# Attention scores in two float32r parts, two heads stacked in the array's rows, the mask added by matmul, and outputs normalised through memory

### Which function is being tuned?

```python
# x (8, 512, 256), ctx_512 (8, 1601, 128), H = 16 heads of D = 16
def _L0_xattn_ref(x, cross_input, ...):
    q = _heads(x @ Wq + bq); k = _heads(x @ Wk + bk); v = _heads(x @ Wv + bv)
    att = jnp.einsum('bhqd,bhkd->bhqk', q, k) * scale
    att = jnp.where(causal[None, None], att, -jnp.inf)
    y = jnp.einsum('bhqk,bhkd->bhqd', jax.nn.softmax(att, axis=-1), v)
    qc = _heads(x @ Wcq + bcq)
    kc = _heads(cross_input @ Wck + bck); vc = _heads(cross_input @ Wcv + bcv)
    attc = jnp.einsum('bhqd,bhkd->bhqk', qc, kc) * scale
    y = y + jnp.einsum('bhqk,bhkd->bhqd', jax.nn.softmax(attc, axis=-1), vc)
    return y.transpose(0, 2, 1, 3).reshape(x.shape[0], T, C) @ Wp + bp

x = x + _L0_xattn_ref(_layernorm(x), ctx_512, ...)
# then a gated recurrence over the 8 batch entries, on 512 rows at a time:
#   c = sigmoid(x@wf.T + c@uf.T + bf) * c + sigmoid(x@wi.T + c@ui.T + bi) * tanh(x@wc.T + c@uc.T + bc)
x = x + tanh(_layernorm(x) @ wo.T + c_final @ uo.T + bo)
```

### What does the change do?

Queries and keys are cut into two float32r parts (one activation and one VectorE operation per piece; GpSimd no longer takes part), and a score has 48 rows: three products of parts. Two heads lie in rows 0 to 63 and 64 to 127, and their two matmuls stand one behind the other and write two PSUM banks. One exp and one semaphore step serve two heads. A unit of maxima now holds two heads and two of the three rotating banks; VectorE takes both in one reduce where the banks are neighbours and in two where they are not. The causal mask is added in PSUM by four further matmuls per diagonal block. The three transposes of a step are gone: VectorE inverts the whole 128x512 output, four rows of it go to device memory and come back spread over 16 rows each, and GpSimd multiplies. Loads of the operands keep their bytes and number.

```diff
-PARTS = 3
-K_PART = [0, 1, 2, 0, 1, 0]
-Q_PART = [0, 0, 0, 1, 1, 2]
+PAIRS = G // 2
+HALF = P // 2
+
+PARTS = 2
+K_PART = [0, 1, 0]
+Q_PART = [0, 0, 1]
 SLOTS = len(K_PART)
 ROWS = SLOTS * D
 MAX_ROW = ROWS
...
-        SELF_MAX = [("smax", h, qts) for h in range(G) for qts in ((0, 2), (1,), (3,))]
-        CROSS_MAX = [("cmax", h, qt, c) for h in range(G) for qt in range(NQ) for c in range(NFULL)]
-        CROSS_MAX += [("crem", qt) for qt in range(NQ)]
+        SELF_MAX = [("smax", pr, blocks) for pr in range(PAIRS)
+                    for blocks in (((3, 0),), ((2, 0), (0, 3 * P)), ((1, 0),))]
+        CROSS_MAX = [("cmax", pr, qt, c) for pr in range(PAIRS) for qt in range(NQ) for c in range(NFULL)]
+        CROSS_MAX += [("crem", pr) for pr in range(PAIRS)]
         SMAX_T, CMAX_T = ("smax_t",), ("cmax_t",)
-        PRE_UNITS = SELF_MAX + CROSS_MAX[:6] + [SMAX_T] + CROSS_MAX[6:]
-        STEP_ORDER = PRE_UNITS[:3] + [CMAX_T] + PRE_UNITS[3:]
+        PRE_UNITS = SELF_MAX + CROSS_MAX[:3] + [SMAX_T] + CROSS_MAX[3:]
+        STEP_ORDER = PRE_UNITS[:2] + [CMAX_T] + PRE_UNITS[2:]
...
+        def banks_of(kind):
+
+            return 1 if kind in (SMAX_T, CMAX_T) else PAIRS
+
+        STEP_BANKS = sum(map(banks_of, STEP_ORDER))
+        assert STEP_BANKS % MISC_BANKS == 0
+
+        def places_of_units():
+
+
+            order = PRE_UNITS + STEP_ORDER * HG
+            at, begun, holder, places = 0, [0] * MISC_BANKS, {}, []
+            for kind in order:
+                banks = [(at + n) % MISC_BANKS for n in range(banks_of(kind))]
+                before = sorted({holder[k] for k in banks if k in holder})
+                begun[banks[0]] += 1
+                own = (banks[0], begun[banks[0]])
+                holder.update({k: own for k in banks})
+                places.append((banks, before, own))
+                at += len(banks)
+            return places
+
...
-        OUTPUT_PIECES = {12: ("turn", 1, 1), 14: ("invert", 1, 1), 20: ("back", 1, 1),
-                         30: ("turn", 0, 0), 32: ("invert", 0, 0)}
+        OUTPUT_PIECES = {6: ("invert", 1, 1), 20: ("invert", 0, 0)}
...
                 for n in range(SLOTS):
                     for dst, src, part in ((kc_sb, kc_d, K_PART[n]), (k_sb, self_d[1], K_PART[n]),
                                            (q_sb, self_d[0], Q_PART[n]), (cq_sb, self_d[2], Q_PART[n])):
-                        sp.dma_start(dst[slot][n * D:(n + 1) * D, :, :],
-                                     src[part, bass.ds(r0, GR), :].rearrange("(h d) t -> d h t", d=D)
-                                     ).then_inc(qk_loaded[slot], 16)
+                        for hb in range(2):
+                            at = hb * HALF + n * D
+                            sp.dma_start(dst[slot][at:at + D, :, :],
+                                         src[part, bass.ds(r0, GR), :].rearrange("(r h d) t -> h d r t", h=2, d=D)[hb]
+                                         ).then_inc(qk_loaded[slot], 16)
...
+            def spread_den(kind, s):
+
+                sp.wait_ge(rec_ready, s * 2 + 1 + kind)
+                for h in range(G):
+                    row = h * BLK + D
+                    sp.dma_start(rec_d[kind, h:h + 1, :], r_sb[kind][row:row + 1, :]).then_inc(rec_stored[kind], 16)
+                sp.wait_ge(rec_stored[kind], s * G * 16 + G * 16)
+                for h in range(G):
+                    sp.dma_start(den[kind][h * BLK:h * BLK + D, :],
+                                 rec_d[kind, h, :].partition_broadcast(D)).then_inc(den_loaded[kind], 16)
...
-                pool.wait_ge(rec_ready, s * 2 + 1 + kind)
-                o = o_t[kind][:, :, 0:D]
-                nc.gpsimd.tensor_tensor(out=o, in0=o, in1=rec[kind][:, :, :].broadcast_to([P, QB, D]),
-                                        op=ALU.mult).then_inc(y_scaled, 1)
...
-                for h in range(G):
-                    act.wait_ge(scores_ready, n * G + h + 1)
-                    nc.scalar.activation(buf[0:keys, h, lo:T], ps[0:keys, h, lo:T], ACT.Exp,
+                for pr in range(PAIRS):
+                    two = slice(pr * 2, pr * 2 + 2)
+                    act.wait_ge(scores_ready, n * PAIRS + pr + 1)
+                    nc.scalar.activation(buf[0:keys, two, lo:T], ps[0:keys, two, lo:T], ACT.Exp,
                                          scale=float(1.0 / np.sqrt(D))).then_inc(probs_ready, 1)
-                    if h == COPY_AFTER and between:
-                        copy_output(*between)
+                if between:
+                    copy_output(*between)
...
                 lhs, rhs = (kc_sb, cq_sb) if ctx else (k_sb, q_sb)
-                nc.tensor.matmul(ps[0:keys, h, lo:T], lhs[g][0:ROWS_M, h, j * P:j * P + keys],
-                                 rhs[g][0:ROWS_M, h, lo:T], start=True, stop=True).then_inc(scores_ready, 1)
+                for hb in range(2):
+                    rows2 = slice(hb * HALF, hb * HALF + ROWS_M)
+                    mm = nc.tensor.matmul(ps[0:keys, pr * 2 + hb, lo:T],
+                                          lhs[g][rows2, pr, j * P:j * P + keys].bitcast(F32R),
+                                          rhs[g][rows2, pr, lo:T].bitcast(F32R), start=True, stop=True)
+                mm.then_inc(scores_ready, 1)
...
-                bank = unit.bank
-                if unit.has_before:
-
-                    pe.wait_ge(misc_used[unit.at], unit.before)
+                for at, count in unit.before:
+
+                    pe.wait_ge(misc_used[at], count)
                 if kind[0] == "smax":
-                    _, h, qts = kind
-                    at = 0
-                    for qt in qts:
+                    _, pr, blocks = kind
+                    for qt, c0 in blocks:
                         w = (qt + 1) * P
-                        mm = nc.tensor.matmul(bank[:, at:at + w], q_sb[ng][0:ROWS, h, qt * P:w], k_sb[ng][0:ROWS, h, 0:w],
+                        for hb in range(2):
+                            rows2 = slice(hb * HALF, hb * HALF + ROWS)
+                            nc.tensor.matmul(ps[:, unit.banks[hb], c0:c0 + w],
+                                             q_sb[ng][rows2, pr, qt * P:w].bitcast(F32R),
+                                             k_sb[ng][rows2, pr, 0:w].bitcast(F32R), start=True, stop=False)
+                        for n in range(2):
+                            for hb in range(2):
+                                rows2 = slice(hb * HALF, hb * HALF + HALF)
+                                mm = nc.tensor.matmul(ps[:, unit.banks[hb], c0 + qt * P:c0 + w], pick[rows2, n, :],
+                                                      mask_of[rows2, n, :], start=False, stop=(n == 1))
+                elif kind[0] == "cmax":
+                    _, pr, qt, c = kind
+                    for hb in range(2):
+                        rows2 = slice(hb * HALF, hb * HALF + ROWS)
+                        mm = nc.tensor.matmul(ps[:, unit.banks[hb], :], cq_sb[ng][rows2, pr, qt * P:(qt + 1) * P].bitcast(F32R),
+                                              kc_sb[ng][rows2, pr, c * BANK:(c + 1) * BANK].bitcast(F32R),
                                               start=True, stop=True)
...
-                dve.wait_ge(part3_made, n + 1)
-                nc.vector.tensor_tensor(out=rest[at][:, 0:w], in0=full[at][:, 0:w], in1=st[:, 0, :],
-                                        op=ALU.subtract).then_inc(rest_made, 1)
-                dve.wait_ge(rest_made, n + 1 + CUT_RING)
-                nc.vector.tensor_copy(st[:, 1, :], rest[at][:, 0:w]).then_inc(part2_made, 1)
+                dve.wait_ge(high_made, n + 1)
+                nc.vector.scalar_tensor_tensor(out=st[:, 1, :].bitcast(F32R), in0=ps[:, bank, 0:w], scalar=cols[:, col:col + 1],
+                                               in1=st[:, 0, :], op0=ALU.add, op1=ALU.subtract).then_inc(unit_evacuated, 1)
...
-            def turn(kind, s):
+            def invert(kind, s):
...
-                if kind and not (isinstance(s, int) and s == 0):
-
-                    dve.wait_ge(y_turned, s)
-                nc.vector.transpose(o_t[kind][:, :, :].rearrange("p b e -> p (b e)"), o_sb[kind][:, :]).then_inc(o_turned, 1)
-
-            def invert(kind, s):
-
-                dve.wait_ge(o_turned, s * 2 + 1 + kind)
-                nc.vector.reciprocal(rec[kind][:, :, :], o_t[kind][:, :, D:DA]).then_inc(rec_ready, 1)
...
+                if not (isinstance(s, int) and s == 0):
+
+                    dve.wait_ge(rec_stored[kind], s * G * 16)
+                nc.vector.reciprocal(r_sb[kind][:, :], o_sb[kind][:, :]).then_inc(rec_ready, 1)
...
+                together = unit.banks[1] == unit.banks[0] + 1
+                halves = [(slice(unit.banks[0], unit.banks[0] + 2), slice(0, 2))] if together else [
+                    (slice(bank, bank + 1), slice(hb, hb + 1)) for hb, bank in enumerate(unit.banks)]
                 if kind[0] == "smax":
-                    _, h, qts = kind
```

(116 more changed lines are left out.)

187 lines of the change are left out of this document (95 added, 92 removed).

### What did one profiled run look like?

One profiled execution on the slowest core, in us unless ns is written; L12 is line 12 of the kernel. 1 busy time (PEld: TensorE's weight loads), 2 busy tenths in 40 slices (PEclk: granted clock), 3 DMA queues, 4 the chain that ended last, 5 costly groups with the idle time before them and its releaser, 6 DMA issues.

```text
span 2107.9 us, 39031 instructions
## 1 busy us (share of the span) xinstructions
PE 1960.6 (93%) x10784; PEld 730.5 (35%) x10784; DVE 1681.9 (80%) x3636; ACT 1308.9 (62%) x2656; POOL 363.4 (17%) x449
## 2 busy tenths in 40 slices
PE   6999669999999999999999999999999999699994
PEld 4555313333333233233323333332333332255552
DVE  6999667989999799789979988987999998243445
ACT  4666306777777677677767776776777777511222
POOL 4666440110000001010000000110000001110112
PEclk9999858999999999999999999999999999899997
DMA  4888994566654545566654454565665410000002
GB/s 163 322 315 277 252 156 59 67 75 74 77 72 61 62 61 68 65 72 75 81 68 61 61 62 61 68 76 65 71 77 70 61 65 15 25 10 20 20 0 80
DMA packets 115880, 184.06 MB, mean 87 GB/s; under 512 B 17248, under 2 KB 85344, under 8 KB 115424
## 3 DMA queue, kind: packets, MB, share of 16 engines
q1 hardware_dynamic: 114960, 179.55, 49.3%
q10 hardware_dynamic: 720, 2.11, 0.3%
HBM read 115.18 MB, written 61.68 MB: 84 GB/s over the span
## 4 chain that ended last, share of the span: by engine, by line
PE 77%; issue 6%; DVE 6%; DMA 3%; POOL 3%; ACT 3%; SPq 1%; DVEq 0%; ACTq 0%; POOLq 0%
PE ps L922 23%; PE ps L901 20%; PE ps L944 17%; PE ps L939 4%; PE ps L1041 4%; PE ps L1050 4%; PE ps L1020 3%; DVE rest L1099 2%; ACT probs L740 1%; POOL self_st L573 1%; DVE mx_c L1220 1%; DMA kc_d<-kc_st 1%; DVE v_st L1112 1%; DMA q_sb<-neg 1%; POOL kc_st L573 1%
## 5 line engine op out<-in xcount | busy, mean ns | idle before, releaser
L740 ACT ACTIVATE probs<-ps 128x512 f32<-128x512 f32 (+4 forms) x2176 | 1040.1, 572 | 416.8 <-PE ps L901 416.8
L1220 DVE TENSOR_REDUCE mx_c<-ps 128x1 f32<-128x512 f32 x1536 | 956.7, 680 | 103.3 <-PE ps L944 99.6
L944 PE MATMUL ps<-kc_sb,cq_sb 96*128 96x512 bf16 x1536 | 543.3, 391 | 0.6 <-DVE mx_c L1220 0.4
L922 PE MATMUL ps<-probs,v_sb 128*17 128x512 f32 (+4 forms) x4352 | 540.7, 569 | 1.3 <-issue 0.2
L901 PE MATMUL ps<-cq_sb,kc_sb 98*128 98x512 bf16 (+1 forms) x1664 | 541.1, 380 | 0.7 <-issue 0.3
L1209 DVE CUSTOM_DVE_ANT_0 ps<-ps,mask_qk 128x128 f32<-128x128 f32 (+3 forms) x512 | 235.9, 518 | 79.6 <-PE ps L939 74.4
L944 PEld LDWEIGHTS ps<-kc_sb,cq_sb 96*128 96x128 bf16 x1536 | 123.8, 97 | 462.2 <-issue 217.5
L599 POOL TENSOR_SCALAR_AFFINE_SELECT probs<-probs 128x512 f32<-128x512 f32 x128 | 81.2, 634 | 881.7 <-ACT probs L740 881.6
L901 PEld LDWEIGHTS ps<-cq_sb,kc_sb 98*128 98x128 bf16 (+1 forms) x1664 | 161.9, 99 | 184.8 <-ACT probs L740 50.4
L901 PE MATMUL ps<-q_sb,k_sb 98*128 98x256 bf16 (+3 forms) x512 | 127.6, 318 | 32.6 <-DMA q_sb<-neg 18.9
L939 PE MATMUL ps<-k_sb,q_sb 96*128 96x128 bf16 (+3 forms) x512 | 138.0, 327 | 14.6 <-DVE mx_s L1209 13.5
(11 more groups left out here) (97 smaller groups left out, 1563.6 us busy)
## 6 DMA issues: line engine op xcount, KB each, us to landing
kc_sb<-kc_d SPq DMA_DIRECT2D x192, 200.1 KB, 8.4
kc_d<-kc_st SPq DMA_DIRECT2D x16, 1200.8 KB, 5.5
v_d<-v_st SPq DMA_DIRECT2D x8, 2312.0 KB, 10.7
v_sb<-v_d SPq DMA_DIRECT2D x32, 578.0 KB, 13.6
k_sb<-k_d SPq DMA_DIRECT2D x192, 64.0 KB, 8.4
q_sb<-q_d SPq DMA_DIRECT2D x192, 64.0 KB, 7.9
cq_sb<-cq_d SPq DMA_DIRECT2D x192, 64.0 KB, 8.9
ctx_in<-in_ctx_t SPq DMA_DIRECT2D x8, 800.5 KB, 13.0
```

Source lines behind the costliest of these rows:

```text
L740: nc.scalar.activation(buf[0:keys, h, lo:T], ps[0:keys, h, lo:T], ACT.Exp, scale=float(1.0 / np.sqrt(D))).then_inc(probs_ready, 1)
L922: mm = nc.tensor.matmul(ps[32 * h:32 * h + DA, ACC_BANK, lo:T], v_sb[g % 2][0:keys, t, h, :], buf[0:keys, h, lo:T], start=first, stop=last ...
L944: mm = nc.tensor.matmul(bank[:, :], cq_sb[ng][0:ROWS, h, qt * P:(qt + 1) * P], kc_sb[ng][0:ROWS, h, c * BANK:(c + 1) * BANK], start=True, ...
L1220: nc.vector.tensor_reduce(out=mx_c[:, c, qt * G + h:qt * G + h + 1], in_=bank[:, :], op=ALU.max, axis=AX.X).then_inc(used, 1)
```

### How long did it take before?

| | value |
|---|---|
| median of three runs | 2105.37 us |
| span of the profiled execution | 2107.9 us |
| TensorE matmuls busy | 1960.6 us, 93% |
| VectorE busy | 1681.9 us, 80% |
| ScalarE busy | 1308.9 us, 62% |
| GpSimd busy | 363.4 us, 17% |
| chain that ended last | PE 77%, issue 6%, DVE 6%, DMA 3% |
| cross maxima, L1220, 1536 reduces | 956.7 us |
| their scores, L944, 1536 matmuls | 543.3 us |
| value matmuls, L922, 4352 records | 540.7 us |
| exp, L740, 2176 activations | 1040.1 us |
| masked self maxima, L1209, 512 | 235.9 us |

### What was predicted before the run?

VectorE and the bank ring were taken to bound stage B: a step of about 58 us, 10 more, gives +310 us over 31 steps; stage A gives -30 us. Forecast 2385 us, 2225 to 2530 holding it 8 times in 10.

### Did it help?

Slower: a run takes 48.0% more time than it did.

The changed kernel takes 3119.82 us (median of 4 runs, 3105.31 to 3126.77) against 2106.21 us before: the ratio is 1.480, 95% interval 1.476 to 1.484, 1014 us more.

What follows compares the result with a forecast made beforehand.

Steps and rivals of the forecast that it cites:

- Refilling and reading no longer overlap: Stage B bank ring: TensorE waits for the reduce's end before refilling, a gap somewhat over 0.5 us a unit.
- About 28 gaps, 15 us a step: Stage B: about 28 of 32 two-bank units a step show the refill gap, 15 us, making the step about 58 us.
- VectorE's work stays near 43 us a step: Stage B: mask, accumulator reads and transposes go, two reciprocals of about 2.6 us each come; work stays near 43 us.
- TensorE is relieved, half of the score time goes: Stage B: score matmuls run two heads at a time, halving their time; mask matmuls give little back.
- Stage A, freed of GpSimd's cut and half of ScalarE's passes, gives 30 us: Stage A: less GpSimd and ScalarE work, but TensorE and transfers nearly full and stores a third larger; -30 us.
- The other side, 1960 us with gaps of 0.2 us: Stage B: reordered loads and cheap reciprocals leave 28 gaps totalling 5.6 us, 44 us a step; chance of faster 0.10.

### Why was the prediction wrong?

The direction and the hand-over of banks as its cause were right; the length of the gap that it leaves was not, by a factor of two. 279 us more was forecast (2385 us, at most 2530), 1014 us more was measured (3120 us).

**The main cause of the measured outcome** is the hand-over of the banks for the row maxima. A unit holds two of three PSUM banks, so the next unit always needs one that VectorE is still reading; TensorE refills only behind the reduce, and VectorE reads only behind the refill. Put alone into the kernel before, by one changed wait and with its unstacked bfloat16 operands, this hand-over took 3089.4 us against 2105.8, 984 us more, the fall of TensorE's granted clock from 0.98 to 0.80 included. Undone in the changed kernel, by handing each bank over by itself (which also makes VectorE reduce the two heads one by one and lets their matmuls drift apart), it gave back 518 us: 2601.6 us, with the clock up from 0.66 to 0.77. The two numbers differ, so the terms do not simply add; a reading that fits, and that no run isolates, is that the kernel before, with TensorE busy 98% of a step, can make up for no pause, while the changed one keeps other losses.

**"Refilling and reading no longer overlap": right.** Between 856 and 861 us of the changed kernel, at the full clock, VectorE reads for 1.23 us, then waits 0.60 us for the refill, a cycle of 1.82 us; a gap of somewhat over 0.5 us was predicted.

**"About 28 gaps, 15 us a step": the step that failed.** A step took 80.0 us, 46.3 of VectorE's work and 33.7 of its idle time, where 58 was forecast, 43 and 15; the idle time before was 5.6. The number of gaps was near, 30 a step; their length was the mis-sized term, 1.1 us in the mean and not 0.5. Cross reduces alone waited (56.6 + 33.3) / 3.75 = 24.0 us a step, 1.0 us a unit. The sum took the best refill at the full clock for the mean one. Of the 86 gaps before cross reduces between 700 and 1000 us, 33 lasted 0.47 to 0.60 us (19.2 us together), 28 lasted 0.89 to 0.92 us (25.0 us), and 25 lasted 1.27 to 3.23 us (45.8 us): half of this waiting is in the long ones. Two things were missing from the sum:

- The granted clock. The sum carried it over silently at 0.98 of 2.4 GHz, and it was 0.66. Before the change TensorE's matmuls were busy 294.8 of 300 us, after it 230.6. In a stretch at 1.2 GHz the gap is 0.89 us where no other work is in the way, and a group of value matmuls takes 1.91 us instead of 1.05. With every pair of score matmuls issued twice the clock rose to 0.81 and the kernel fell to 3032.7 us, 87 us less with more work, and the hand-over alone in the kernel before took the clock from 0.98 to 0.80. From the Trainium skill, "TensorE: Matmul & The Clock Gate", section "What's actually happening": half rate is the default and activity releases it. These two runs agree in direction: more work with the higher clock, new pauses with the lower one.
- The one queue of TensorE. When its bank comes free, a refill can stand behind a value group or a wait for an exp. This chain of the changed kernel, in order of time (start, length), shows both ahead of one reduce:

```profile
810.36 1.91 ACT probs L776 x2
812.27 0.04 issue
812.31 0.80 PE ps L938 x2
813.11 1.84 PE ps L961 x8
814.95 0.75 PE ps L990 x2
815.69 0.02 issue
815.72 1.24 DVE mx_c L1268
```

VectorE had ended its reduce at 812.49 and began the next at 815.72, 3.23 us later: exps, scores that waited for the exps to free their banks, a value group at half clock, and only then the refill. Here the second hand-over that the change made coarser takes part: one exp now frees two banks of scores at once. From the Trainium skill, "TensorE: Matmul & The Clock Gate", section "Step-by-step: what each phase is for": weight loads are pulled ahead, matmuls stay in program order. The order of the matmuls in this chain agrees.

**"VectorE's work stays near 43 us a step": near, with one term short.** It was 46.3 us, 3 us more. A reciprocal of 512 columns was put at 2.6 us from one of 16 columns, and took 3.34 us; 0.7 us twice a step, about half of the 3 us, 47 us in 32 steps. With a copy in its place, which leaves the division out, the copy took 0.52 us and the whole kernel 182 us less (2937.3 us), 2.85 us for each. From the Trainium skill, "VectorE: DVE Perf Modes", section "First, the fixed hardware budget": the reciprocal runs as an iterative divide with a repeat count of 8. The trace fits an operation that repeats: 3.34 us against 0.52 us for a copy of the same columns, a ratio of 6.4.

**"TensorE is relieved, half of the score time goes": too large for a refill, and of no use.** Two stacked 512-column matmuls took 0.50 us together, where two bfloat16 ones, one behind the other, took 0.61 us in the kernel before: they do run side by side, but a refill of one unit becomes a fifth shorter and not half. The engine was then paused, slowed to half clock and behind its own waits; it was busy 78% of the span instead of 93%, and the span was 996 us longer.

**"Stage A, freed of GpSimd's cut and half of ScalarE's passes, gives 30 us": half right.** Its last projection started at 235.3 us instead of 254.3, 19 us earlier, with TensorE busy in all of the stretch from 100 to 200 us and the transfers at 1.03 of the DMA engines' time.

**The other side, 1960 us with gaps of 0.2 us**, did not come: the smallest of the 86 gaps is 0.47 us.

What stays open: with single banks and without the reciprocals the kernel still took 2477.3 us, 372 us over the one before, with VectorE idle 99 us of 300 and the clock at 0.76. Clock, order of the one queue and waits for row maxima are all in it. Issuing the score pairs twice with single banks raised the clock from 0.77 to 0.85 and left the time as it was (2617.3 against 2601.6 us), so the clock alone is not shown to be the rest. Another dealing of units among the tiles was not tried, nor was the hand-over of score banks to the exps, two at a time, undone. In the changed kernel the weight loads of these scores waited 16.9 us of 300 for exps, those of the cross maxima 113.4 us for VectorE, which makes it the smaller of the two hand-overs there; what it costs in time is not shown.

### What carries over to other kernels?

When a unit of work is made to hold more buffers, count whether the next unit fits into those that are free; if it does not, producer and consumer take turns. Here, with both nearly full before, that cost 1.0 us a unit, where the shortest refills cost 0.5 to 0.6. Price a hand-over from the worst stretch of the trace too, with what stands ahead of the refill in an in-order queue, at both levels of the clock. Relieving an engine whose granted clock can fall is no gain by itself where new waits take the place of its work.

### What did the hardware show that was not expected?

- The busy time of TensorE's matmuls did not tell its clock: 0.66 in the changed kernel and 0.80 in the kernel before with the hand-over by twos, both at 80.0 us a step and with the matmuls busy 230.6 and 230.5 us of 300.
- A reciprocal of 128x512 float32 took 3.34 us on VectorE, a copy of the same tile 0.52 us, a maximum of 512 columns from PSUM 0.69 us.
- More TensorE work made a kernel faster: 3119.8 to 3032.7 us with every score pair issued twice.
- Two neighbouring banks in one reduce saved little: 1.22 us for 1024 columns against 1.29 us for two reduces of 512 back to back.
